# Gate and up rests side by side, one down product for both rests, another limit on banks for scores, rotary positions at another time

### What is the reference?

```python
mi = rms_norm(hidden_states, ln_post_attn_w)
v_out = jax.nn.silu(mi @ v_gate) * (mi @ v_up) @ v_down
l_out = jax.nn.silu(mi @ l_gate) * (mi @ l_up) @ l_down
hidden_states = hidden_states + jnp.where(vm, v_out, l_out)
```

### What was edited?

The 48 remaining channels of gate and of up are computed in two parts of the array, at columns 0 and 64, into partitions 0 to 47 and 64 to 111 of one bank. The remaining channels of both experts lie in one tile of the activations and of the down weights (partitions 0 to 47 and 64 to 111, zeros in between), and one down matmul per half of the tokens reads 112 rows. GpSimd writes the zeros. In the simulation, scores may hold six banks instead of four, the durations of the two products are lower, and the position table (`pos`), on which the rotary table rests, starts at 30 us at the earliest.

```diff
+UPPER = slice(64, 64 + MLAST)
...
-    "gateup": [("PE", 3.5), ("ACT", .42, "silu"), ("DVE", 1.2)], "down": [("PE", 2.65), ("DVE", .75)],
+    "gateup": [("PE", 3.5), ("ACT", .42, "silu"), ("DVE", 1.2)], "down": [("PE", 2.4), ("DVE", .75)],
...
+    "gateup tail": [("PE", 1.8), ("ACT", .42, "silu"), ("DVE", 1.2)],
...
-         "rot": 40.0, "halves": 40.0}
+         "rot": 40.0, "pos": 30.0, "halves": 40.0}
...
-SLACK, HELD = .04, 4
+SLACK, HELD = .04, 6
...
             def load_mlp():
+                sp.wait_ge(gap_zeroed, 1)
...
-                    sp.dma_start(w_down[0:MLAST, n, MT - 1, :], l1[w][full:MLP, :]).then_inc(mlp_loaded, 16)
+                    sp.dma_start(w_down[64 * n:64 * n + MLAST, 0, MT - 1, :], l1[w][full:MLP, :]).then_inc(mlp_loaded, 16)
...
-                each = len(todo) // n_parts
-                for t, n in todo[part * each:(part + 1) * each]:
+                for t, n in todo[len(todo) * part // n_parts:len(todo) * (part + 1) // n_parts]:
...
+                    if i == MT - 1:
+                        wait_free(pe, step)
+                        for e in range(2):
+                            for k in range(KD):
+                                for n in range(2):
+                                    last = mm(bank_of(step)[64 * n:64 * n + MLAST, 0:T], w_gu[:, 2 * n + e, k, cols],
+                                              hT[s][:, e, k, :], start=(e == 0 and k == 0),
+                                              stop=(e == 1 and k == KD - 1), tile_position=(0, 64 * n))
+                        last.then_inc(filled[unit[step][0]], 1)
+                        continue
                     products(step, [(wide(n), [(w_gu[:, 2 * n + e, k, cols], hT[s][:, e, k, :])
                                                for e in range(2) for k in range(KD)]) for n in range(2)])
...
-                    rows = [slice(0, P if m < MT - 1 else MLAST) for m in range(MT)]
-                    in_parts(step, [(acts[s][rows[m], e, m, :], w_down[rows[m], e, m, :])
-                                    for m in range(MT) for e in range(2)])
+                    whole = [(acts[s][:, e, m, :], w_down[:, e, m, :]) for m in range(MT - 1) for e in range(2)]
+                    in_parts(step, whole + [(acts[s][0:UPPER.stop, 0, MT - 1, :], w_down[0:UPPER.stop, 0, MT - 1, :])])
...
-                    rows = slice(0, P if i < MT - 1 else MLAST)
-                    nc.scalar.activation(sg[s][rows, i, :], src[rows, 0:T], ACT.Silu).then_inc(silu_ready, 1)
+                    rows, gate = (slice(0, P),) * 2 if i < MT - 1 else (UPPER, slice(0, MLAST))
+                    nc.scalar.activation(sg[s][rows, i, :], src[gate, 0:T], ACT.Silu).then_inc(silu_ready, 1)
...
+            nc.gpsimd.memset(w_down[32:64, 0, MT - 1, :], 0.0).then_inc(gap_zeroed, 1)
+            pool.wait_ge(gap_zeroed, 1)
...
+                    if phase == 5:
+
+                        pool.wait_ge(rstd_ready, root_no[step])
+                        nc.gpsimd.memset(acts[s][32:64, 0, MT - 1, :], 0.0).then_inc(acts_zeroed, 1)
+                        pool.wait_ge(acts_zeroed, zero_no[b])
...
-                    rows = slice(0, P if i < MT - 1 else MLAST)
+                    rows, up = (slice(0, P), slice(T, 2 * T)) if i < MT - 1 else (UPPER, slice(0, T))
...
+                    if i == MT - 1:
+                        dve.wait_ge(acts_zeroed, zero_no[b])
                     for e in range(2):
-                        last = tt(acts[s][rows, e, i, :], sg[s][rows, i, :], expert[rows, s, e, :], ALU.mult)
+                        to = acts[s][:, e, i, :] if i < MT - 1 else acts[s][64 * e:64 * e + MLAST, 0, i, :]
+                        last = tt(to, sg[s][rows, i, :], expert[rows, s, e, :], ALU.mult)
```

More of the change, by code:

```diff
@@ L68, in work @@
     kind, phase, b, i = st
+    if (kind, i) == ("gateup", MT - 1):
+        kind = "gateup tail"
     w = WORK.get((kind, PHASES.get(phase))) or WORK.get((kind, phase)) or WORK[kind]
@@ L709, in fused_layers @@
         halves_ready = sem("halves_ready")
+        gap_zeroed = sem("gap_zeroed")
+        acts_zeroed = sem("acts_zeroed")
         dve_step = sem("dve_step")
@@ L772, in fused_layers @@
                            for e in ("DVE", "POOL"))
+        zero_no = {st[2]: n + 1 for n, st in enumerate(st for st in order["POOL"] if st[:2] == ("stats", 5))}
         block = ctx.enter_context(nc.Block())
@@ L1564, in _ @@
                 elif kind == "gateup":
-                    rows = slice(0, P if i < MT - 1 else MLAST)
+                    rows, up = (slice(0, P), slice(T, 2 * T)) if i < MT - 1 else (UPPER, slice(0, T))
                     dve.wait_ge(silu_ready, nth["ACT", step])
-                    ins = tt(sg[s][rows, i, :], src[rows, T:2 * T], sg[s][rows, i, :], ALU.mult)
+                    ins = tt(sg[s][rows, i, :], src[rows, up], sg[s][rows, i, :], ALU.mult)
                     ins.then_inc(free, 1)
                     wait_drained(dve, step)
+                    if i == MT - 1:
+                        dve.wait_ge(acts_zeroed, zero_no[b])
                     for e in range(2):
-                        last = tt(acts[s][rows, e, i, :], sg[s][rows, i, :], expert[rows, s, e, :], ALU.mult)
+                        to = acts[s][:, e, i, :] if i < MT - 1 else acts[s][64 * e:64 * e + MLAST, 0, i, :]
+                        last = tt(to, sg[s][rows, i, :], expert[rows, s, e, :], ALU.mult)
                     last.then_inc(acts_ready, 1)
```

### What does the profiler show before the change?

How to read it: one execution, slowest core, us unless ns; L and a number is a source line. 1 busy time by engine, 2 the same in 40 slices (tenths; PEclk the granted TensorE clock), 3 DMA queues, 4 the chain that set the end, 5 groups by cost and what they waited for, 6 DMA issues and landing times.

```text
span 1001.6 us, 16738 instructions
## 1 busy us (share of the span) xinstructions
PE 916.5 (92%) x6224; PEld 677.2 (68%) x6224; DVE 509.2 (51%) x1872; ACT 428.0 (43%) x1074; POOL 38.9 (4%) x60
## 2 busy tenths in 40 slices
PE   1799989977899999999998899998888999999997
PEld 1577767555567878777776678755554778776776
DVE  0577733665454224848322993455454433377741
ACT  1575713233332236848227862232333403375841
POOL 3001010000000000000000001000000000000000
PEclk9899999997879999999999999989886999999999
DMA  9200210400000002002232001040000000200000
GB/s 320 91 1 1 85 43 1 170 3 1 1 1 1 1 1 84 1 19 79 73 108 84 1 1 44 1 170 2 1 1 2 1 1 1 84 1 1 1 1 22
DMA packets 23247, 37.69 MB, mean 38 GB/s; under 512 B 2400, under 2 KB 17328, under 8 KB 23168
## 3 DMA queue, kind: packets, MB, share of 16 engines
q1 hardware_dynamic: 20656, 29.97, 8.9%
q0 software_dynamic: 912, 3.51, 0.9%
q10 hardware_dynamic: 1600, 3.15, 0.9%
HBM read 35.57 MB, written 1.05 MB: 37 GB/s over the span
## 4 chain that ended last, share of the span: by engine, by line
PE 82%; DVE 9%; issue 3%; ACT 3%; DMA 2%; SPq 1%; POOL 0%; DVEq 0%; ACTq 0%
PE bank L1001 31%; PE bank L1015 18%; PE bank L906 8%; PE bank L990 6%; PE bank L978 5%; PE bank L951 5%; PE bank L1024 4%; PE bank L930 4%; DMA iota<-const_iota 2%; DVE masked L1459 1%; DVE probs L1477 1%; DVE h L1492 1%; PE bank L940 1%; DVE unread L1459 1%; DVE qc_tmp L1437 1%
## 5 line engine op out<-in xcount | busy, mean ns | idle before, releaser
L1276 ACT ACTIVATE probs<-masked,negmax 128x256 f32<-128x256 f32 x256 | 127.0, 498 | 33.6 <-DVE negmax L1459 20.4
L1459 DVE CUSTOM_DVE_ANT_0 masked<-bank,media 128x256 f32<-128x256 f32 x256 | 95.7, 420 | 63.8 <-PE bank L906 32.4
L1001 PE MATMUL bank<-hT,w_gu 128*128 128x256 f32 (+1 forms) x384 | 87.5, 382 | 0.0
L1477 DVE TENSOR_SCALAR probs<-probs,rsum 128x256 f32<-128x256 f32 x256 | 81.9, 362 | 4.6
L1001 PEld LDWEIGHTS bank<-hT,w_gu 128*128 128x128 f32 (+1 forms) x384 | 67.0, 179 | 17.6 <-issue 5.0
L951 PE MATMUL bank<-ident,probs 128*128 128x128 f32 x512 | 70.1, 278 | 8.5 <-DVE probs L1477 8.3
L951 PEld LDWEIGHTS bank<-ident,probs 128*128 128x128 f32 x512 | 57.1, 141 | 27.3 <-issue 24.8
L1294 ACT ACTIVATE probsT<-bank 128x512 f32<-128x512 f32 (+1 forms) x128 | 59.7, 555 | 32.7 <-PE bank L930 18.1
L906 PE MATMUL bank<-kT,qT 64*128 64x256 f32 x512 | 69.2, 400 | 0.0
L1001 PE MATMUL bank<-hT,w_q 128*128 128x256 f32 x256 | 61.0, 383 | 2.2 <-ACT hT L1216 2.2
L978 PE MATMUL bank<-probsT,v 128*64 128x256 f32 x512 | 61.7, 385 | 1.4 <-DVE probsT L1469 1.2
(11 more groups left out here) (159 smaller groups left out, 1420.8 us busy)
## 6 DMA issues: line engine op xcount, KB each, us to landing
w<-L_W SPq DMA_DIRECT2D x8, 1024.0 KB, 7.6
w_kv<-L_Wkv SPq DMA_DIRECT2D x6, 512.0 KB, 4.6
w_q<-L_Wq SPq DMA_DIRECT2D x3, 1024.0 KB, 7.5
w_o<-L_Wo SPq DMA_DIRECT2D x3, 1024.0 KB, 5.6
w_gu<-L_v_gate SPq DMA_DIRECT2D x2, 688.0 KB, 4.5
w_gu<-L_l_gate SPq DMA_DIRECT2D x2, 688.0 KB, 5.8
w_gu<-L_v_up SPq DMA_DIRECT2D x2, 688.0 KB, 7.5
w_gu<-L_l_up SPq DMA_DIRECT2D x2, 688.0 KB, 8.9
```

The costliest lines, as they stand in the source:

```text
L1001: last = mm(bank_of(key)[0:rows, cols], stationary, moving, start=(n == 0), stop=(n == len(terms) - 1))
L1276: last = nc.scalar.activation(probs[:, m % PROBS, t, :], masked[:, m % MASKED, t, :], ACT.Exp, bias=negmax[:, m % SMALL, t:t + 1], scale=-1.0,
L1459: last = nc.vector.tensor_tensor_reduce(out=less, in0=bank_of(step)[:, t * T:t * T + cols], in1=mask, scale=1.0, scalar=BIG, op0=ALU.add, ...
L1477: last = ts(p_t, p_t, rsum[:, m % SMALL, t:t + 1], None, ALU.mult)
```

### What were the times without the change?

| what | value |
|---|---|
| time, median of 3 runs | 1008.38 us (1003.84 to 1010.39) |
| the profiled execution: its time, its span | 1003.44 us, 1001.6 us |
| granted TensorE clock, mean | 0.959 of full speed |
| TensorE matmul busy | 916.5 us, 92% of the span |
| TensorE weight load busy | 677.2 us, 68% |
| VectorE, ScalarE busy | 509.2 us (51%), 428.0 us (43%) |
| GpSimd busy | 38.9 us (4%) |
| chain of waits that ended last: TensorE, VectorE, DMA | 82%, 9%, 2% of the span |

### Faster or slower?

Run time went down by 1.6%.

The changed kernel takes 991.86 us (median of 4, 990.11 to 993.3), the kernel before, run beside it, 1007.36 us: a ratio of 0.9839 with a 95% interval of 0.9807 to 0.9871, 15.5 us less. The profiled execution took 990.11 us, its span is 988.3 us, its mean granted clock 0.937 of full speed, against 0.959 before.

What follows compares the result with a forecast made beforehand. The prediction took TensorE to bound the kernel nearly everywhere. Its terms, 6.9 + 4.5 + 6.9 = 18.3 us with six banks at zero, led from 1008.38 us to about 990 us, range 979 to 1002 us.

Steps and rivals of the forecast that it cites:

- the rests: Rest of gate and up, 64 records from 14.6 to 7.7 us: 6.9 us less; down product: 4.5 us less.
- the start: With position steps later in VectorE's order, h is there when the first key product ends: 6.9 us less.
- Six banks: Six banks instead of four for scores rearrange the order of work, may give or take some microseconds: put at zero.
- work taken from TensorE shortens the span almost one for one: TensorE bounds the kernel nearly everywhere, so less work there shortens the span by almost as much; no size of its own.
- The gap in TensorE: After the first key product TensorE waits 6.91 us for h, from 23.45 to 30.36 us; claimed to go.
- slower outcome: Too few banks for projections and transposes, TensorE idle costs 41 us: about 1031 us; slower by over 1% has 0.05.

### Why the prediction came out near, and which step was wrong

The forecast was 990 us, the measured time 991.9 us, and the direction and the size of the sum were right. Two of its three terms held, the rests and the start. One step failed: the prediction put the wider limit on banks for scores at zero.

**Main cause.** Two parts of the change shorten the kernel, and the third takes some of that back. The rests side by side, with one down product for both, are worth about 11 us. The later position table is worth about 8 us. Six banks for scores cost about 5 us. From 1007.4 us, less 11.4 and 8.4 us and with 5 us added, this leads to 992.6 us; the kernel measured 991.9 us.

**The rests, forecast 6.9 + 4.5 = 11.4 us.** This held. The 64 records of gate and up fell from 14.6 to 7.7 us and the down rests from 9.0 to 4.8 us, 11.1 us of TensorE's busy time. With the rests put back and all else changed, the kernel took 1004.4 us, 11.4 us more by the ratios. Two kernels with four banks and the later position table, one with the old rests and one with the new, took 997.5 and 986.5 us, 11.0 us apart. So the step "work taken from TensorE shortens the span almost one for one" is shown. The Trainium skill, TensorEngine Tiling (Array Packing), section "Key Properties", says that tiles operate independently and can run matmuls in parallel. The trace agrees: with gate and up alternating between the two halves of the columns 16 records take 1.93 us, and with all gate matmuls ahead of all up matmuls 2.83 us.

**The start, forecast 6.9 us.** The mechanism was right. In the kernel before VectorE had stood until 24.14 us (the prediction has 24.09) for the last small transfer of the positions, and statistics and norm behind it. With that one edit alone on the kernel before, 8.4 us went (ratio 0.9917, interval 0.9885 to 0.9949, that is 5.1 to 11.6 us, so the forecast lies within it); with that one edit undone in the changed kernel it took 1000.0 us, 8 us more. The gap in TensorE was gone, as forecast. What remains ahead of it is another small transfer, which the prediction did not reckon with: ScalarE waits for the gates ahead of the first context copy, until 21.93 us in the changed kernel's trace and until 19.16 us in that of the kernel before, and the first key product starts at 22.46 and 19.69 us.

**Six banks, forecast zero.** This step failed, and the zero had no sum behind it. The changed kernel with four banks took 986.5 us against 991.9 us. The zero hides two effects of opposite sign. In the layers with 64-wide heads, six banks let scores be made further ahead, and TensorE no longer waits 8.3 us for normalized probabilities (0.3 us after); the stretch between the two rounds' middle layers is 8.0 us shorter than with four banks, the end 6.0 us. In the self and narrow cross attention TensorE runs into transposes of `q_tok`, the tile with the queries and, beside them, a number for each row that VectorE takes from the scores, so VectorE must first read the scores: 14.3 us of waits in six places, 0.8 us with four banks. Its granted clock from 250 to 300 us is 0.66 there, against 0.83, with 46.75 and 46.39 us busy. The start and first middle layer are 11.0 us longer than with four banks, the second middle layer 7.3 us: 18.3 us lost against 14.0 us gained. The two sums are rough, as some matmuls change pieces; their difference, 4.3 us, is that of the two spans.

That the loss belongs to those layers is shown by the kernel with six banks only for 64-wide heads: 972.05 us (ratio 0.9666, interval 0.962 to 0.9712), with the clock from 250 to 300 us at 0.83 again and both kinds of waits gone.

The loss is matmuls that run longer, and not more idle time. The same 6208 matmuls are busy 918.8 us in the changed kernel and 896.0 us in the one with six banks only for 64-wide heads, 22.8 us more, while TensorE idles 69.5 us in the former and 78.1 us in the latter, 8.6 us less; that makes the 14.2 us between their spans. The largest increases are those of narrow products of the middle layer: 256 records of 9 rows take 30.1 instead of 24.2 us, 256 records of 8 rows 25.3 instead of 19.6 us. The clock would account for nearly all of it, by an estimate from the mean clocks: 0.937 over 988.3 us is 62 us short of full speed, 0.958 over 974.1 us is 41 us short, and the 21 us between them are near the 22.8 us. What brings the clock down, the waits for `q_tok` or the other order of the narrow products, is open: they came and went together in every run.

Two pairs of rows show what the clock does to a matmul group. The first is of records on the gate and up weights in the changed kernel, at a low clock and after full clock is back:

```profile
292.91 5.97 PE L1011 MATMUL bank<-hT,w_gu 128*128 128x256 f32 x16 [0.70 <-DVE hT L1457]
...
306.70 7.17 PE L1011 MATMUL bank<-hT,w_gu 128*128 128x256 f32 x32
```

16 records take 5.97 us, and 32 take 7.17 us, that is 3.6 us for 16. The granted clock over the first row is 0.61, and 3.6 us divided by 0.61 is 5.9 us. The second pair is of 16 records of a narrow product, at 0.50 and at 1.00, where the time is 1.8 times as long:

```profile
278.87 2.09 PE L940 MATMUL bank<-qc,kc 9*128 9x256 f32 x16
...
305.62 1.15 PE L940 MATMUL bank<-qc,kc 9*128 9x256 f32 x16
```

The Trainium skill, TensorE: Matmul & The Clock Gate, section "Part 1: The HAM clock gate", gives the two levels as 1.2 and 2.4 GHz. The trace agrees with a lower level at half of the full one: from 250 to 260 us and from 270 to 280 us the granted clock is 0.50, from 300 to 350 us 1.00.

**Why the total was near all the same.** The forecast sum was 18.3 us and 15.5 us were measured: the start gave 1.5 us more than was forecast, the rests 0.3 us less by work, and six banks took some 5 us; that leaves 14.5 us, and the last 1 us lies within the interval. The range of 979 to 1002 us allowed for that; the sum itself did not. That the total came so near is in part luck: the two effects of six banks happened to cancel but for 5 us. The prediction weighed six banks by idle time alone, and its slower outcome, TensorE idling more for want of banks, did not come: TensorE idled 85.1 us in the kernel before and 69.5 us in the changed one. The loss came by the clock, which the profile of before already showed below full there: 0.90 from 200 to 250 us and 0.83 from 250 to 300 us.

### What carries over to other kernels?

Where an engine is busy nearly throughout, as TensorE is here for 92% of the span, work saved by packing matmuls side by side can come out of the span one for one. A setup step that waits for a late, small transfer belongs behind all that the first real work needs: here VectorE stood 9.41 us at such a step with statistics and norm behind it. A limit for running ahead should be set for each kind of layer and judged piece by piece: here about 14 us of gain and 18 us of loss hid behind one number, and with six banks in only the layers that gain the kernel took 972.1 us, 14 us less than with four everywhere and 20 us less than with six everywhere. Idle time is not the whole price of an order of work: here the dearer order idled less, and its matmuls ran longer.

### What did the hardware show that was not expected?

TensorE can be busy 46.75 of 50 us and still have a granted clock of 0.66, as from 250 to 300 us in the changed kernel; from 300 to 350 us, at 48.65 us busy, it is 1.00. From 270 to 280 us TensorE is busy all 10 us at 0.50, with products of 9 rows, products of 32 columns and a few transposes; products of the same forms run at 1.00 from 303.76 to 306.70 us, between groups on the gate and up weights. What in the first stretch lowers the clock was not tried. While the first weights were loading, a transfer of 1 KB (iota) landed 15.7 us after its issue in the kernel before, and one of 2 KB (gates) 14.4 us after it in the changed kernel and 11.8 us after it in the kernel before.
